# Self attention and the joint stage of a decoder layer in one block of the program

## The diff under test

The blocks of the self attention and of the joint stage become one function, `attend`, with one program for each engine. `first_halves(k)` is called after each unit of the last two self-attention steps (k from 0 to 23) and puts in pieces of the first three halves of the joint stage; sums are read back and inverted by halves. The joint stage's queries, its attention outputs and the feed-forward weights take over buffers of the self attention, and its PSUM banks take over banks of it; where a buffer is taken over, an engine waits for its last use. Stores of the self attention's output move from ScalarE's queue to SyncE's. In the projections the row maxima begin at half 4 instead of 3, the store semaphores are split by tensor, and the first guard is loaded from half 6 on; their semaphores are cleared in the next block. A memset of the joint stage's keys moves from VectorE to GpSimd.

```diff
         with ExitStack() as attention:
+            xv = attention.enter_context(nc.sbuf_tensor("xv", [P, B, NH, VW], F32, side="right"))
+            xk_pt = attention.enter_context(nc.sbuf_tensor("xk_pt", [P, PARTS, KC, B * CT], BF16, side="right"))
             att = Attention(nc, attention, keep, ident)
...
+            with ExitStack() as first:
+                over = project(nc, first, io, scratch, ident, att, xv, xk_pt, ctx_stored)
+                attend(nc, keep, io, scratch, ident, att, residual, x2T, xv, xmax, weights, ctx_stored, over)
...
-    FIRST_WITH = 3
+    FIRST_WITH = 4
...
+                if n == N - 2:
+                    att.load_guard(sp, 0, 0)
...
-            att.load_guard(sp, 0, 0)
...
+
+        q_self = att.q_aug
+        q_aug = q_self[:, :, :, :].rearrange("p g h t -> p (g h t)").rearrange("p (n g h t) -> p n g h t", n=2, g=NG, h=HG)
+        wq = xnT[:, 1, 0, :].rearrange("p (c m n) -> p c m n", c=KC, m=KC)
+        un_g = k_self[:, :, :].rearrange("p g t -> p (g t)").bitcast(F32).rearrange("p (n c t) -> p n c t", n=2, c=KC)
+        inv_g = v_self[:, :, :, :].rearrange("p g k w -> p (g k w)").rearrange("p (c t) -> p c t", c=KC)
+        w = [x2T[:, :, :, :].rearrange("p n c t -> p (n c t)"), probs[:, 2].rearrange("p h t -> p (h t)")]
+
+        scores_ps = m_.ps("scores_ps", [P, 2, 2, TH])
         u_ps = m_.ps("u_ps", [P, TH])
...
-
+        turned_max = scores_ps[0:HG * T // P, 1, 1, 0:P]
+        st_ps = scores_ps[:, 0]
+        mx_ps = scores_ps[:, 1].rearrange("p a (h t) -> p a h t", h=HG)
+        w_ps = att.mx_ps[:, 0:2]
+        turn_ps = att.mx_ps[:, 2]
...
+            def store_self(b, g, half):
+
+                sp.wait_ge(self_u, b * (NG * 2) + (g * 2 + half + 2))
+                sp.dma_start(scratch["u_self"][bass.ds(b, 1), half, g].rearrange("o p t -> (o p) t"),
+                             u_sb[:, half, :]).then_inc(self_stored[half], 16)
+
+            sp.dma_start(sbo[:, :], io["sbo"].rearrange("(a n) -> a n", a=1).broadcast_to([P, D])
...
+            for u in range(2):
+                sp.wait_ge(att.q_stored[u], 16 * B)
+                sp.wait_ge(att.k_stored[u], 16 * NT * B)
+                sp.wait_ge(att.v_stored[u], 16 * B)
+            for x in over:
+                sp.sem_clear(x)
             sp.dma_start(wo_f[:, :, :], io["swo"].rearrange("(c p) n -> p c n", p=P)).then_inc(s["wo_f_in"], 16)
-            load_f_u(1)
...
+            def group(b, g, after):
+                if after >= 3:
+                    sp.wait_ge(self_pv, b * (NG * NU) + (g * NU + NBUF))
+                    att.load(sp, scratch, *ahead(b, g, 3))
+                if after == 1:
+                    sp.wait_ge(s["recip_f"], 1)
+                    store_f_inv(0)
+                    store_f_inv(1)
+                    sp.wait_ge(s["inv_f_stored"], 32)
+                    load_f_inv(0)
+                if after == 0:
+                    sp.wait_ge(s["recip_f"], 2)
+                    for n in range(2, 6):
+                        store_f_inv(n)
+                    sp.wait_ge(s["inv_f_stored"], 96)
+                    load_f_inv(2)
+                store_self(b, g, 0)
+                if after == 1:
+                    load_f_inv(1)
+                if after >= 1:
+                    att.load_guard(sp, *ahead(b, g, 1))
+                if g < 2:
+
+                    sp.dma_start(residual[:, bass.ds(b * 2 + g, 1)].rearrange("p o k d -> p (o k) d"),
+                                 io["x"].rearrange("(b u k p) d -> b u p k d", b=B, u=2, p=P)[
+                                     bass.ds(b, 1), g].rearrange("o p k d -> (o p) k d")).then_inc(x_in, 16)
+                if after == 2:
+                    for half in range(2):
+                        sp.wait_ge(self_stored[half], 16 * (1 + NGRP - 2 - half))
+                    for n in range(2):
+                        load_f_sums(n)
+                        load_f_u(n)
+                if after == 1:
+                    load_f_u(2)
+                    for n in range(2, 6):
+                        load_f_sums(n)
+                if after == 0:
+                    store_parts(0)
+                    for a in range(2):
+                        load_q(0, a)
+                    load_f_u(3)
+                    load_f_inv(3)
+                    store_parts(1)
+                    load_q(1, 0)
+                store_self(b, g, 1)
+
+            run_groups(sp, group)
+            load_q(1, 1)
+            for side in range(2):
+                sp.wait_ge(self_stored[side], ALL_STORED)
+            for n in range(6, N):
+                load_f_sums(n)
             load_guard(0)
             load_guard(1)
+            sp.wait_ge(att.max_taken, NGRP * NF)
             sp.dma_start(wo_g[:, :, :], io["xwo"].rearrange("(c p) n -> p c n", p=P)).then_inc(s["wo_g_in"], 16)
+            sp.wait_ge(self_pv, ALL_PV)
             for k, name, chunks in ((0, "w1T", KC), (1, "w2T", HC)):
...
+                if not last:
+                    pe.wait_ge(att.max_taken, NGRP * NF)
...
+                if m == 0 and c == 0:
+                    pe.wait_ge(self_exp, ALL_EXP)
...
+            def first_halves(k):
+                if k == 6:
+                    pe.wait_ge(s["wo_f_in"], 16)
+                for n, at in ((0, 6), (1, 10), (2, 20)):
+                    if k == at:
+                        for a in range(2):
+                            project_out("o_f", n, a)
+                if k == 12:
+                    pe.wait_ge(s["wq_set"], 1)
+                for n, at in ((0, 12), (1, 16)):
+                    if k == at:
+                        for c in range(KC):
+                            transpose("t_f", n, c)
+                    if k == at + 2:
+                        for a in range(KC):
+                            project_q(n, a)
+
+            for u in range(2):
...
+                        first_halves((1 - after) * NU + u)
+
+            run_groups(pe, group)
...
+            def first_halves(k):
+                for n, at in ((0, 10), (1, 14)):
+                    if k == at:
+                        normalise("f", n)
+                for n, at in ((0, 13), (1, 17)):
+                    if k == at:
+                        for c in range(KC):
+                            take_transposed_f(n, c)
+                    if k == at + 2:
+                        for a in range(KC):
+                            take_queries(n, a)
+                        first_part(n)
+                    if k == at + 4:
+                        second_part(n)
+
...
+                    if u == NT - 1:
+                        take_self(b, g, 0)
+                    if after == 3 and u == NT:
+                        order_weights()
+                    if after <= 1:
+                        first_halves((1 - after) * NU + u)
+                take_self(b, g, 1)
+
+            run_groups(act, group)
             normalise("f", 2)
...
+            for u in range(2):
+                pool.wait_ge(att.q_stored[u], 16 * B)
+                pool.wait_ge(att.k_stored[u], 16 * NT * B)
+                pool.wait_ge(att.v_stored[u], 16 * B)
             pool.memset(magic[:, :], MAGIC).then_inc(s["const_set"], 1)
             pool.memset(minus_half[:, :], -0.5).then_inc(s["const_set"], 1)
             pool.wait_ge(s["const_set"], 2)
+            pool.memset(k_aug[ROWS:ROWS + 2, :, :, :, :], -1.0).then_inc(s["ones_set"], 1)
...
+            def first_halves(k):
+                for n, at in ((0, 4), (1, 8), (2, 17)):
+                    if k == at:
+                        normalise_f(n)
+                for n, at in ((0, 9), (1, 13)):
+                    if k == at:
+                        invert_std("f", n)
+                if k == 20:
+                    bias(0)
+
...
+                        att.maximum(dve, *ahead(b, g, 2), f)
+                if after == 2:
+                    invert_self_sums(0, 2)
+
+            def invert_self_sums(first, last):
+                dve.wait_ge(s["sums_f_in"], 16 * last)
+                part = sums_f[:, first:last, :]
+                nc.vector.reciprocal(part, part).then_inc(s["recip_f"], 1)
...
+            run_groups(dve, group)
             for n in range(2):
                 for a in range(2):
                     add_residual("f", n, a)
                 statistics("f", n)
+            invert_self_sums(2, 6)
             for n in range(2):
                 rest(n)
```

More of the change, by code:

```diff
@@ L504, in project @@
         running.close()
[L506 to L510, removed]
+        return m.sems
 def causal_units():
@@ L605, in __init__ @@
         self.mask = m.sb("mask", [P, TH])
-        self.unused = m.sb("unused", [P, sum(x[3] for f in fills for x in f if x[4])], BF16)
+        self.unused = m.sb("unused", [P, NMAX, TH], BF16)
         self.part_max = m.sb("part_max", [P, HG, T // P + NT])
@@ L623, in __init__ @@
         self.guard_done = m.sem("guard_done")
-        self.pj_stored = [m.sem(f"pj_stored{u}") for u in range(2)]
```

(127 more changed lines are left out.)

353 lines of the change are left out of this document (103 added, 250 removed).

## What the kernel has to compute

```python
def _layernorm(x, axis=-1, eps=1e-05):
    m = jnp.mean(x, axis=axis, keepdims=True)
    v = jnp.var(x, axis=axis, keepdims=True)
    return (x - m) / jnp.sqrt(v + eps)

# attn: 16 heads of 16, 4 key heads, rotary, causal, softmax, @ Wo + bo
# xattn: queries from x, keys and values from the 77 context rows, softmax, @ Wo.T + bo
# ffn: _qlinear (256 -> 1024), exact gelu, _qlinear (1024 -> 256)
def _quant_per_tensor(x):
    scale = jnp.maximum(jnp.max(jnp.abs(x)), MIN_RANGE) / QP      # QP = 127
    return (_ste_round(x / scale), scale)

def _qlinear(x2d, w, b):
    xq, sx = _quant_per_tensor(x2d)
    wq, sw = _quant_per_tensor(w)
    return (jnp.matmul(xq, wq.T) + b[None, :]) * (sw * sx)

x = _layernorm(x + _L0_attn_ref(x, ...))
x = _layernorm(x + _L0_xattn_ref(x, ctx_1024, ...))
x = _layernorm(x + _L0_ffn_ref(x, ...))
```

## Where the time went without the edit

| | before |
|---|---|
| time, median of 3 runs | 1038.71 us (1038.38 to 1043.93) |
| profiled execution, its own time | 1035.79 us |
| its span in the profile | 1034.1 us |
| TensorE, VectorE, ScalarE, GpSimd busy | 827.6, 716.3, 599.3, 243.0 us |
| projections, up to the first self-attention scores | 0 to 144.6 us |
| self attention | 144.6 to 591 us, TensorE busy 428.8 |
| joint stage, opening | 591 to 686 us, TensorE busy 37.0 |
| joint stage, loop | 686 to about 890 us |
| feed-forward | about 890 to 1034 us |

### Its profile

One profiled execution on the slowest core, in us unless ns is written; L12 is line 12 of the kernel. 1 busy time (PEld: TensorE's weight loads), 2 busy tenths in 40 slices (PEclk: granted clock), 3 DMA queues, 4 the chain that ended last, 5 costly groups with the idle time before them and its releaser, 6 DMA issues. The chain is left out here.

```text
span 1034.1 us, 17833 instructions
## 1 busy us (share of the span) xinstructions
PE 827.6 (80%) x5353; PEld 358.3 (35%) x5356; DVE 716.3 (69%) x2003; ACT 599.3 (58%) x844; POOL 243.0 (23%) x284
## 2 busy tenths in 40 slices
PE   7867559999899989999999727268889878659585
PEld 4533213333333333333332114134445434332253
DVE  3669948888888879888885034356466655348797
ACT  2432327666676656676667605138466755439885
POOL 2000001122112211122112211222333211117166
PEclk9877659999999999999999959569899988769899
DMA  6546241222222212211210044955777675412012
GB/s 225 162 151 194 60 144 46 80 66 65 88 81 70 64 57 68 78 55 49 86 42 23 32 149 121 168 135 140 203 209 201 188 195 175 151 35 95 1 66 98
DMA packets 82024, 111.45 MB, mean 108 GB/s; under 512 B 24709, under 2 KB 55690, under 8 KB 78858
## 3 DMA queue, kind: packets, MB, share of 16 engines
q1 hardware_dynamic: 77322, 101.88, 34.1%
q10 hardware_dynamic: 4608, 8.39, 2.3%
HBM read 66.51 MB, written 42.94 MB: 106 GB/s over the span
## 5 line engine op out<-in xcount | busy, mean ns | idle before, releaser
L851 ACT ACTIVATE sb_probs<-sb_st_ps 128x1024 f32<-128x1024 f32 (+3 forms) x384 | 290.4, 809 | 151.5 <-PE sb_st_ps L781 142.9
L675 DVE CUSTOM_DVE_ANT_0 sa_unused<-sa_mx_ps,sa_mask 128x512 bf16<-128x512 f32 (+3 forms) x512 | 222.2, 486 | 36.1 <-PE sa_mx_ps L657 30.4
L657 PE MATMUL sa_mx_ps<-sa_k_aug,sa_q_aug 96*128 96x512 bf16 (+3 forms) x768 | 212.4, 340 | 28.0 <-DVE sa_part_max L679 12.1
L781 PE MATMUL sb_st_ps<-sa_q_aug,sa_k_aug 98*128 98x512 bf16 (+3 forms) x768 | 187.8, 330 | 26.8 <-SPq L739 10.1
L888 POOL TENSOR_SCALAR_AFFINE_SELECT sb_probs<-sb_probs 128x512 f32<-128x512 f32 x128 | 81.5, 637 | 482.2 <-ACT sb_probs L851 482.0
L679 DVE TENSOR_REDUCE sa_part_max<-sa_mx_ps 128x1 f32<-128x512 f32 x256 | 164.6, 683 | 39.2 <-PE sa_mx_ps L657 37.6
L796 PE MATMUL sb_u_ps<-sb_probs,sa_v_aug 128*32 128x512 f32 (+3 forms) x1536 | 165.0, 503 | 0.1
L657 PEld LDWEIGHTS sa_mx_ps<-sa_k_aug,sa_q_aug 96*128 96x128 bf16 x768 | 69.9, 98 | 174.5 <-DVE sa_part_max L675 96.0
L1312 ACT ACTIVATE tl_probs<-tl_st_ps 77x1024 f32<-77x1024 f32 x64 | 64.9, 1015 | 79.8 <-PE tl_st_ps L1210 79.8
L781 PEld LDWEIGHTS sb_st_ps<-sa_q_aug,sa_k_aug 98*128 98x128 bf16 x768 | 61.5, 98 | 110.4 <-ACT sb_probs L851 55.3
L1170 PE MATMUL tl_w_ps<-tl_wo_f,tl_un_f 128*128 128x256 f32 x128 | 36.4, 441 | 48.6 <-POOL tl_un_f L1384 48.6
(11 more groups left out here) (150 smaller groups left out, 1061.8 us busy)
## 6 DMA issues: line engine op xcount, KB each, us to landing
u_self<-sb_u_sb ACTq DMA_DIRECT2D x32, 256.0 KB, 3.3
u_cross<-tl_u_sb SPq DMA_DIRECT2D x32, 256.0 KB, 4.5
q_parts<-pj_parts SPq DMA_DIRECT2D x8, 768.0 KB, 3.6
sa_q_aug<-q_parts SPq DMA_DIRECT2D x16, 384.0 KB
xq_parts<-tl_parts SPq DMA_DIRECT2D x8, 768.0 KB, 6.6
tl_q_aug<-xq_parts SPq DMA_DIRECT2D x16, 384.0 KB, 5.2
pj_xT<-in_xT SPq DMA_DIRECT2D x8, 512.0 KB, 4.3
sa_q_aug<-q_parts SPq DMA_DIRECT2D x16, 256.0 KB
```

What stands on the lines that cost most here:

```text
L657: mm = pe.matmul(self.mx_ps[:, f % NMAX, at:at + w], self.q_aug[0:ROWS, g, h, c * P:(c + 1) * P], self.k_aug[0:ROWS, g, k0:k0 + w], start= ...
L675: last = nc.vector.tensor_tensor_reduce(self.unused[:, off:off + w], scores_in, self.mask[:, TH - w:TH], 1.0, -3.0e38, ALU.add, ALU.max, s ...
L781: mm = pe.matmul(st_ps[:, x, y, 0:w], k_aug[0:ROWS + 2, g, kb * P:(kb + 1) * P], q_aug[0:ROWS + 2, g, 2 * x + y, half * TH + q0:half * TH ...
L851: nc.scalar.activation(probs[:, u % NBUF, 2 * x:2 * x + 2, 0:w], st_ps[:, x, :, 0:w], ACT.Exp, scale=QK_SCALE).then_inc(exp_done, 1)
```

## Timing with the edit

Faster: a run takes 4.4% less time than it did.

| | before | after |
|---|---|---|
| time, median | 1040.01 us (4 runs, 1038.38 to 1043.93) | 993.97 us (4 runs, 991.00 to 998.02) |
| ratio to before | 1 | 0.9555 (95% interval 0.9509 to 0.9600) |
| span of the profiled execution | 1034.1 us | 993.1 us |
| TensorE, VectorE, ScalarE, GpSimd busy | 827.6, 716.3, 599.3, 243.0 us | 835.4, 714.8, 598.6, 249.3 us |

The engines do nearly the same work; waiting has gone. The windows view of the kernel after shows the stretches that answer to the earlier trace rows: the end of the self attention, now from TensorE's first inserted projection on, and the opening of the joint stage. The columns are those of the earlier trace rows.

A forecast was written before the change was run, and what follows sets the result against it. The prediction took the kernel, where the change acts, to be bound by a chain of latencies, not an engine. Its terms, 95 - 25 - 26 = 44 us gained, gave a forecast of 993 us, range 972 to 1016.

The forecast's parts named there:

- The price of the mixing, 25 us: Last two self-attention steps: the moved first part costs 20.5 us of matmuls and transposes, 25 us with stalls.
- no work left: Last two self-attention steps: VectorE has no work left there and TensorE idles only 4.3 us of 28.
- in-order waits that were feared: Last two self-attention steps: GpSimd's and TensorE's waits stop them for 57 us; about 1046 us in all; chance of slower 0.04.
- The part that stays, 26 us: Opening of the joint stage: 26 us from the end of the self attention to the end of the weight maxima.
- The start of the self attention, no change: Start of the self attention: an earlier guard load gains little, a memset before GpSimd's first selections gives about as much back.
- Later stages at their old pace: Loop and feed-forward: the sum 95 - 25 - 26 held no term for them.

## Afterwards

### Why the prediction was right, and which of its terms were not

The forecast was 993 us and the time 994.0. The mechanism was right: a chain of latencies moved beside work that fills TensorE. Of its terms one held (25 us for the price of the move), one was 10 us too small (26 us for what stays of the opening) and two were put at nothing and moved by -13.0 and +6.6 us. That these errors nearly cancel is luck.

**The main cause.** Before, nothing but the opening of the joint stage ran in the 95.1 us between the end of the self attention and the end of the weight maxima; now these are 36.1 us. The first 57 us, a chain of loads, reciprocals, projections, norms and queries up to the first maxima matmul, are gone from it. With the first halves' pieces put behind the last self-attention step, and the rest of the change kept, the opening took 74.0 us; early loads, the common block and the new order of the work are in these 21 us, and were not undone one by one. Working on the pieces beside the last two steps takes out another 37.9 us and makes the self attention 19.6 us longer: with them put behind, the kernel took 1009.2 us, 0.9723 of before against 0.9555. So of the 46 us gained the mixing is worth 15 to 17, and the store semaphores split by tensor in the projections, worth 10 to 12 (1004.0 us, 0.9667, with the waits joined again), are the largest other part that was undone.

**The price of the mixing, 25 us.** The forecast charged 20.5 us of matmuls and some stalls to the last two self-attention steps. The self attention grew by 24.4 us. From the first output copy of the last two steps to the end it takes 56.4 us instead of 37.1, so 19.3 of the 24.4 lie there. The inserted matmuls make 3 x 3.72 + 2 x 3.70 + 2 x 1.09 = 20.7 us, and TensorE's busy time in this stretch grew by 19.2 us, while it idles 5.0 us now and 4.9 before. The windows views, first of the kernel before and then of the kernel after (behind the length of the stretch comes TensorE's busy time):

```profile
553.90:591.00 37.10, 32.22 (x238) 8.18 (x236) 4.05 (x20) 29.18 (x41) 12.33 (x14) 1.00 0.06 23
```

```profile
546.00:602.40 56.40, 51.37 (x326) 22.81 (x324) 17.65 (x49) 40.80 (x61) 25.95 (x22) 1.00 0.33 87
```

The forecast had taken its idle time, 4.3 us, and "no work left" for VectorE from the last 28 us alone; over both steps, 535 to 591 us, TensorE idled 5.0 us and VectorE was busy for 20.8. The in-order waits that were feared hardly cost: GpSimd's multiplication held up a selection and TensorE's values once by a microsecond, as the timeline of the kernel after shows.

```profile
547.19 2.37 POOL L1388 TENSOR_TENSOR tl_un_f<-tl_un_f,tl_inv_f 128x1024 f32<-128x1024 f32 x1 [5.63 <-DMA tl_inv_f<-inv_self]
...
549.51 0.64 POOL L1429 TENSOR_SCALAR_AFFINE_SELECT tl_probs<-tl_probs 128x512 f32<-128x512 f32 x1
...
550.20 1.06 PE L1070 MATMUL tl_u_ps<-tl_probs,sa_v_aug 128*32 128x512 f32 x8 [1.03 <-POOL tl_probs L1429]
```

The other 5 us are not the mixing. About 1.4 are put down to the memset that now stands on GpSimd in front of its first selection (from the first scores to the first output copy 15.9 instead of 14.5 us; it was not undone alone), and the rest falls on the two steps in which the hardware loop turns round (32.8 and 32.7 us between output copies instead of 30.0 and 31.8, where the other steps take 27.8 in both kernels). Why these vary was not followed up; another profile of the new program with an unchanged loop, the one with the row maxima from half 3, has 31.6 and 31.2 us.

**The part that stays, 26 us.** The forecast gave 26 us from the end of the self attention to the end of the weight maxima, and this term failed by 10 us: it took 36.1. The estimate came from 19.7 us between the issue of the weights before and the second maximum (the row at 664.0 is the first weight; the second was issued at 664.54), and from maxima that come first and a shorter queue of transfers. It overlooked that SyncE issues everything in one order. Its load of the second half's queries waited 12.0 us for the store of the query parts, and behind it stood the last output, the guards and the weights: the output that was ready at 602.4 us was issued at 617.06, the first weight at 627.51. The Trainium skill, page "DMA: Bandwidth & Descriptors", section "Anatomy of one DMA — SWDGE (gpsimd) path", says that a semaphore wait is served on the issuing sequencer before dispatch, and the DMA engines only consume their queues. The trace agrees for SyncE, by the output's 14.7 us between ready and issued. Moving the query loads behind the weights gave 30.4 us of opening and 987.2 us, moving the weights to the front as well 29.2 us and 987.6 us. So the order explains 6 to 7 of the 10 us. The estimate of 26 was not reached by either order; with the weights in front, VectorE waits 13.5 us for the last sums, which stand behind them.

**The start of the self attention, no change.** The forecast had an earlier guard load gain little and a moved memset give it back. This was wrong by 13.0 us in the profiled execution, and by 10.7 in the mean of five profiles with these projections (133.9 against 144.6 us; of the kernel before there is one). The small gain is there: the guard no longer waits behind the last stores, and from the last issue of the query parts to the first scores it is 3.9 us instead of 7.8. What the forecast did not price is that VectorE no longer waits for stores of the other tensors. With the waits for queries, keys and values joined again, waits of 5.05 and 3.61 us came back (4.95 and 3.51 before the change), the first scores came at 141.4 us and the time rose to 1004.0 us. Starting the row maxima later, which looked like the other candidate, did not show in the time: 995.4 us with the old start. Its one profile has the first scores at 138.0 us, so a few microseconds are not excluded.

**Later stages at their old pace.** The sum of the forecast held nothing for loop and feed-forward. They took 354.6 instead of 348.1 us, and 350.5 to 355.0 in all profiles of the new program. The difference lies in the loop: counting the last 144 us as feed-forward, where TensorE is busy for some 96 us in every profile, the loop took 204.1 us before and 206.5 to 211.1 in the seven profiles of the new program. Its mean granted clock was 0.92 of full before and 0.86 to 0.88 in these seven, and TensorE was busy for 170 us before and 173 to 179 in them. With one profile of before, it stays open whether the change brings the lower clock, and why.

So the terms came out as -13.0 for 0 at the start, +24.4 for +25, -59.0 for -69 (26 instead of 95) and +6.6 for 0: their errors add up to 3 us, less than any of the three large ones. The sum was 44 us gained; the profiled executions differ by 41.0 us and the medians by 46.0.

### What to carry to other kernels

Where a stage opens with a chain of latencies and the stage before it ends with an idle engine, put the chain's pieces beside its last steps; here they cost the busiest engine about their own time (19.3 us for 20.7 us of matmuls) and gave back the chain that they make (37.9 us). Then read the queue that issues the transfers like an engine: a load that waits for a store holds up every transfer behind it, so put what does not wait in front, but expect the next transfer in line to become the wait (30.4 us, then 29.2). A wait for the stores of all tensors makes every buffer wait for the slowest; a semaphore for each tensor was worth 10 to 12 us here with no other work moved.

### What was not expected of the hardware

A store of 768 KB from the query parts took 12.5 us from issue to landing in the opening, while a load of 1 MB of weights took 5.1 us. The DMA view of the kernel after, 602 to 638 us (KB each, median us to landing):

```profile
x2T_kept<-in_w1T SPq DMA_DIRECT2D x1, 1024.0 KB, 5.1
...
xq_parts<-tl_parts SPq DMA_DIRECT2D x1, 768.0 KB, 12.5
```

These are not prices of the two transfers by themselves. Over the whole kernel the store takes 6.6 us in the median of 8. The load of the weights, issued 4.2 us behind that store, and not 24.8 us, when it had landed, took 12.6 us, as the DMA view of the kernel with the weights issued first shows, 603 to 645 us. It took 17.0 us in the kernel before, where five loads of 256 KB had been issued in the 6 us before it.

```profile
x2T_kept<-in_w1T SPq DMA_DIRECT2D x1, 1024.0 KB, 12.6
```

A 256 KB store issued 0.4 us behind the 768 KB store landed with it, 12.8 and 13.1 us after its issue in the two kernels that have this order, though the same store takes 2.5 us in the median of the kernel after. So in these runs the time to landing follows what was issued just before, and not size alone.

The same 16 matmuls of an output projection took 3.72 us among the self attention, where TensorE was granted its full clock (1.00, 2.4 GHz), and 6.46 us in the opening, where it had mostly waited and the mean granted clock was 0.57 in these 6.5 us, between its two levels of 1.2 and 2.4 GHz:

```profile
614.53 6.46 PE L1091 MATMUL sa_mx_ps<-tl_wo_f,tl_un_f 128*128 128x256 f32 x16 [0.89 <-POOL tl_un_f L1388]
```

The matmuls that moved gained a little by this. The same three projections, two queries and their transposes took 24.5 us in the opening of the kernel before and 20.7 us among the self attention: before, the first projection, behind 22.2 us of idle TensorE, took 5.83 us at a mean granted clock of 0.63, and the second half's queries 5.35 us at 0.69, while the other two projections, at full clock (1.00), took 3.72 and 3.62 us.
